# Alternate query tiles on the seven-tile cores, eight key blocks a step turned by TensorE late in the attention with Wo loads around them, and passes of four and five tiles

**Profiler page.** How to read it: one execution, slowest core, us unless ns; L and a number is a source line. 1 busy time by engine, 2 the same in 40 slices (tenths; PEclk the granted TensorE clock), 3 DMA queues, 4 the chain that set the end, 5 groups by cost and what they waited for, 6 DMA issues and landing times.

```text
span 2152.9 us, 43460 instructions; the slowest of 8 cores (2118.2 to 2152.9 us)
## 1 busy us (share of the span) xinstructions
PE 2046.1 (95%) x16800; PEld 1603.0 (74%) x16800; DVE 972.9 (45%) x2064; ACT 577.5 (27%) x853; POOL 242.1 (11%) x415
## 2 busy tenths in 40 slices
PE   4999999999999999999989949999999999999998
PEld 3888888885566656665555527888888888888887
DVE  0000000004788878888777845332323633333336
ACT  0000000003666666666556632000000410000002
POOL 3112222110100000000000000001000100110000
PEclk8999999999999999999999979999999999999999
DMA  9999998765999999999999788755666435556556
GB/s 156 168 168 167 168 173 148 131 119 76 146 155 154 158 157 147 152 144 158 128 134 140 116 140 194 158 118 118 139 125 96 71 62 87 90 93 106 89 90 274
DMA packets 411747, 291.41 MB, mean 135 GB/s; under 512 B 330896, under 2 KB 333072, under 8 KB 411024
## 3 DMA queue, kind: packets, MB, share of 16 engines
q0 software_dynamic: 75440, 174.19, 51.4%
q1 hardware_dynamic: 336096, 114.33, 30.4%
HBM read 367.20 MB, written 14.68 MB: 177 GB/s over the span
## 4 chain that ended last, share of the span: by engine, by line
PE 85%; DMA 6%; issue 4%; DVE 2%; SPq 1%; ACT 0%; POOL 0%; DVEq 0%; POOLq 0%; ACTq 0%
PE P L567 35%; PE P L473 15%; PE P L439 10%; PE P L442 10%; PE P L527 6%; PE P L498 6%; DMA arena<-arena 4%; DMA arena<-xs 2%; SPq L862 1%; PE P L513 1%; DVE arena L751 1%; PE P L605 1%; PE P L582 1%; DVE arena L827 1%; PE P L501 0%
## 5 line engine op out<-in xcount | busy, mean ns | idle before, releaser
L567 PE MATMUL P<-arena 128*128 128x256 bf16 x7168 | 803.1, 274 | 4.1 <-DMA arena<-wt 3.8
L567 PEld LDWEIGHTS P<-arena 128*128 128x128 bf16 x7168 | 702.9, 98 | 89.8 <-issue 5.2
L473 PE MATMUL P<-arena 128*128 128x384 bf16 (+1 forms) x2048 | 457.6, 353 | 0.8 <-DVE arena L735 0.8
L672 ACT ACTIVATE arena<-arena 128x1280 bf16<-128x1280 f32 (+6 forms) x224 | 376.9, 1683 | 285.9 <-DVE arena L755 210.6
L473 PEld LDWEIGHTS P<-arena 128*128 128x128 bf16 x2048 | 190.3, 98 | 156.9 <-issue 2.4
L807 DVE TENSOR_TENSOR arena<-P,arena 128x256 f32<-128x256 f32 x224 | 95.2, 425 | 465.5 <-PE P L567 235.6
L751 DVE TENSOR_SCALAR_CACHE_REDUCE arena<-P 128x768 f32<-128x768 f32 (+3 forms) x224 | 235.1, 1049 | 122.0 <-PE P L498 108.8
L439 PE MATMUL P<-arena 128*128 128x256 bf16 (+1 forms) x2112 | 251.0, 273 | 27.4 <-DMA arena<-xs 27.4
L755 DVE TENSOR_SCALAR_CACHE_REDUCE arena<-P,arena 128x640 f32<-128x640 f32 (+3 forms) x224 | 236.5, 1056 | 45.4 <-PE P L501 22.5
L442 PE MATMUL P<-arena 128*128 128x256 bf16 x2048 | 248.0, 274 | 0.0
L498 PE MATMUL P<-arena 128*128 128x512 bf16 (+3 forms) x896 | 231.8, 341 | 15.8 <-DVE arena L751 9.4
(11 more groups left out here) (45 smaller groups left out, 855.4 us busy)
## 6 DMA issues: line engine op xcount, KB each, us to landing
arena<-xs POOLq DMA_DIRECT2D x124, 512.0 KB, 22.4
arena<-wq POOLq DMA_DIRECT2D x128, 256.0 KB, 5.5
arena<-wo POOLq DMA_DIRECT2D x64, 512.0 KB, 10.7
arena<-wt POOLq DMA_DIRECT2D x64, 512.0 KB, 9.3
arena<-xo SPq DMA_DIRECT2D x56, 256.0 KB, 7.6
out<-arena SPq DMA_DIRECT2D x14, 768.0 KB, 5.0
arena<-wkv POOLq DMA_DIRECT2D x4, 1024.0 KB, 23.3
arena<-arena SPq DMA_TRANSPOSE x224, 5.5
```

The costliest lines, as they stand in the source:

```text
L473: mm = t.matmul(out, m.wq[h % NWQ][:, kc * 128:(kc + 1) * 128], m.x_own[:, r.run(c), kc, :], start=(kc == 0), stop=(kc == DC - 1))
L567: mm = t.matmul(out, m.ctx[:, kc, i * 128:(i + 1) * 128], m.ring[k % 2][:, kc * FW:(kc + 1) * FW], start=(kc == 0), stop=(kc == DC - 1 and ...
L672: sc.activation(m.p[h][d % 2][:, 0:nk * 128], m.s[h][:, 0:nk * 128], AF.Exp, bias=mx[:, col:col + 1], scale=-1.0, accum_out=ls[:, col:col ...
```

**Starting point.**

| what | value |
|---|---|
| time, median of 3 runs | 2153.32 us |
| time of the profiled execution | 2154.5 us |
| its span (core 7, slowest) | 2152.9 us |
| even cores (nine tiles) 0, 2, 4, 6 | 2121.0, 2118.2, 2119.7, 2123.9 us |
| odd cores (seven tiles) 1, 3, 5, 7 | 2150.4, 2147.7, 2143.3, 2152.9 us |
| core 7: TensorE busy | 2046.1 us (95%) |
| core 7, 1240 to 1275 us: TensorE busy, DMA share, granted clock | 8.92 of 35 us, 1.06, 0.66 |
| core 7, 1275 to 1318 us: the same | 33.35 of 43 us, 0.63, 0.88 |
| core 7, 1318 to 1360 us: the same | 42.00 of 42 us, 0.90, 1.00 |
| core 0: TensorE busy | 2001.0 us |

**Reference program.**

```python
# x [4, 2048, 4096]; 32 query heads of 128, 8 key/value heads, causal
q = x @ Wq; k, v = split(x @ Wkv)             # 4 query heads share one k and v
w = softmax(where(causal, -inf, q @ k.T) / sqrt(128))
x = layernorm(x + (w @ v) @ Wo + bo)
h = einsum('bsd,nrd->nbsr', x, lora_A)
x = layernorm(x + x @ W.T + bias + einsum('nbsr,nor->bso', h, lora_B * (2 * lora_weights)))
```

**Patch.** Seven-tile cores walk the tiles in the order 0, 6, 2, 4, 1, 5, 3 (before: 0 to 6), with the query projections in chunks (0, 2, 4, 6) and (1, 3, 5). In the last two pairs of heads on odd cores, and from the end of the query projections on even cores, TensorE turns up to eight key blocks of the second head's weights a step (before: four on odd cores, none on even ones). Block 0 of Wo goes to the query-weight buffers as they come free and not to the ring; its four loads and the first loads of block 1 are spread over steps, and the rest of block 1 and block 2 are held until the last transposing DMA has landed. The first 60 wide products are spread from the end of the query projections to the last step (before: in the last two steps). Nine-tile cores run passes of four and then five tiles with six row buffers (before: five and four, five buffers), so that tiles 4 and 5 of the second pass find rows of their own.

```diff
+        self.q_end = next(d for d in range(self.steps + 1) if self.q_done_before(d) >= len(self.q_tasks))
+        self.first_after = []
+        for c in range(4):
+            step = next(d for d in range(self.steps + 1) if self.q_done_before(d) >= self.first_freed(c))
+            self.first_after.append(self.piece0[step] + 2 * (c % 2))
+        self.ring_early = (2, 4) if p0 else (0, 1, 2, 3)
+        self.ring_after = [self.piece0[self.q_end + j] for j in self.ring_early]
+        first = self.steps - 2 * nt if p0 else self.q_end
+        self.npe_of = [min(8, self.nk(d) - 1) if d >= first else npe for d in range(self.steps)]
...
+    def first_home(self, c):
+        return self.off_wq + 8192 * ((H - 3 + c // 2) % NWQ) + 4096 * (c % 2)
...
-    Role(nt=9, p0=0, order=(0, 6, 3, 1, 7, 4, 2, 8, 5), chunks=((0, 6, 3), (1, 7, 4), (2, 8, 5)), passes=((0, 1, 2, 3, 4), (5, 6, 7, 8)),
+    Role(nt=9, p0=0, order=(0, 6, 3, 1, 7, 4, 2, 8, 5), chunks=((0, 6, 3), (1, 7, 4), (2, 8, 5)), passes=((0, 1, 2, 3), (4, 5, 6, 7, 8)),
...
-    Role(nt=7, p0=9, order=(0, 1, 2, 3, 4, 5, 6), chunks=((0, 1, 2, 3), (4, 5, 6)), passes=((0, 1, 2, 3, 4, 5, 6),),
+    Role(nt=7, p0=9, order=(0, 6, 2, 4, 1, 5, 3), chunks=((0, 2, 4, 6), (1, 3, 5)), passes=((0, 1, 2, 3, 4, 5, 6),),
...
+            for c in range(4):
+                g.wait_ge(S["t_q"], r.first_freed(c))
+                g.wait_ge(S["t_s"], r.first_after[c])
+                g.dma_start(out=m.first[c].rearrange("p (k w) -> p k w", k=8),
+                            in_=d_wo[0][:, 8 * c:8 * c + 8, :]).then_inc(S["wf%d" % c], 16)
+
             g.wait_ge(S["t_q"], len(r.q_tasks))
...
+                            if k == 1 and c < len(r.ring_early):
+                                g.wait_ge(S["t_s"], r.ring_after[c])
+                            if k == 1 and c == len(r.ring_early) or k == 2 and c == 0:
+                                last = r.steps - 1
+                                g.wait_ge(S["tr0%d" % (last % 2)], 16 * (last // 2 + 1))
+                                g.wait_ge(S["tr1%d" % (last % 2)], 16 * (last // 2 + 1))
...
-                for k in range(r.npe):
+                for k in range(r.npe_of[d]):
                     mm = t.transpose(turned_bank[:, k * 128:(k + 1) * 128],
...
-                    if d >= r.steps - 2:
-                        some(early[d - r.steps + 2], 30 // np_)
+                    if d >= r.q_end:
+                        fill = r.fill[d + 1 - r.q_end] - r.fill[d - r.q_end]
+                        some(early, (c + 1) * fill // np_ - c * fill // np_)
...
     def row_of(self, q, i):
-        return self.passes[q].index(i)
+        return i % self.nrow
```

More of the change, by code:

```diff
@@ L1 @@
+import itertools
 import numpy as np
@@ L52, in __init__ @@
         self.nt, self.p0, self.order, self.chunks, self.passes = nt, p0, order, chunks, passes
-        self.slots, self.nslot, self.lead, self.npe = slots, len(slots), lead, npe
+        self.slots, self.nslot, self.lead = slots, len(slots), lead
         self.nkb = p0 + nt
         self.lag, self.pt_at = lag, pt_at
+        self.ne = 2
         self.wq_gap = 3 if p0 else 2
@@ L85, in __init__ @@
         self.off_row = self.off_ring + 2 * SLOT
-        self.nrow = max(len(p) for p in passes)
+        self.nrow = 6 if len(passes) > 1 else nt
         after = self.off_row + self.nrow * 16384
@@ L96, in __init__ @@
         else:
-            self.off_lat, after = after, after + 8192
-            self.off_eye, after = after, after + 256
+            misc = self.tok * 64
+            self.off_lat, misc = misc, misc + 8192
+            self.off_eye, misc = misc, misc + 256
+            assert misc <= self.off_xm
             self.off_hb, after = after, after + self.tok * 2
@@ L146, in __init__ @@
                 self.wq_after[h, c] = min(at, self.piece0[self.steps])
+        self.q_end = next(d for d in range(self.steps + 1) if self.q_done_before(d) >= len(self.q_tasks))
[7 more added lines that the diff above has]
+        self.npe_of = [min(8, self.nk(d) - 1) if d >= first else npe for d in range(self.steps)]
+        self.turned = [0]
+        for d in range(self.steps):
+            self.turned.append(self.turned[-1] + (self.npe_of[d] > 0))
+        self.fill = [0]
+        for d in range(self.q_end, self.steps):
+            self.fill.append(self.ne * (DC - 2) * (d + 1 - self.q_end) // (self.steps - self.q_end))
         self.jobs = []
@@ L213, in pieces, with first_freed @@
         return [(h, k0, n) for h in range(2) for k0, n in ((0, a), (a, nk - a))]
+    def first_home(self, c):
+        return self.off_wq + 8192 * ((H - 3 + c // 2) % NWQ) + 4096 * (c % 2)
+    def first_freed(self, c):
+        return self.q_tasks.index((H - 3 + c // 2, len(self.chunks) - 1)) + 1
     def chunk_of(self, i):
@@ L244, in row_of, with use_of @@
     def row_of(self, q, i):
-        return self.passes[q].index(i)
+        return i % self.nrow
+    def use_of(self, q, i):
+        return i // self.nrow
 ROLES = (
-    Role(nt=9, p0=0, order=(0, 6, 3, 1, 7, 4, 2, 8, 5), chunks=((0, 6, 3), (1, 7, 4), (2, 8, 5)), passes=((0, 1, 2, 3, 4), (5, 6, 7, 8)),
+    Role(nt=9, p0=0, order=(0, 6, 3, 1, 7, 4, 2, 8, 5), chunks=((0, 6, 3), (1, 7, 4), (2, 8, 5)), passes=((0, 1, 2, 3), (4, 5, 6, 7, 8)),
          slots=(OFF_X0, 0, 16384), nsep=5, lead=168, npe=0, lag=3, pt_at=(0, 1, 8, 12, 17, 0, 5, 8, 17)),
-    Role(nt=7, p0=9, order=(0, 1, 2, 3, 4, 5, 6), chunks=((0, 1, 2, 3), (4, 5, 6)), passes=((0, 1, 2, 3, 4, 5, 6),),
+    Role(nt=7, p0=9, order=(0, 6, 2, 4, 1, 5, 3), chunks=((0, 2, 4, 6), (1, 3, 5)), passes=((0, 1, 2, 3, 4, 5, 6),),
          slots=(OFF_X0, 130048, 146432, 113664), nsep=1, lead=128, npe=4, lag=2, pt_at=None),
@@ L302, in build_nc @@
             + [f"xr{r}{c}" for r in range(7) for c in range(2)] + ["bb0", "bb1"]
-            + ["lat", "eye"] + [f"out{r}" for r in range(7)] + [f"outr{r}" for r in range(7)]
+            + ["wf0", "wf1", "wf2", "wf3", "lat", "eye"] + [f"out{r}" for r in range(7)] + [f"outr{r}" for r in range(7)]
             + ["t_kv", "t_q", "t_s", "t_pv", "t_t", "t_g", "t_w", "t_h", "t_y",
@@ L347, in __init__ @@
                 self.ring = [vbf(r.off_ring + s * SLOT, DC * FW) for s in range(2)]
+                self.first = [vbf(r.first_home(c), 8 * FW) for c in range(4)]
                 self.lora = [vbf(r.off_ring + s * SLOT + BLK, FW) for s in range(2)]
@@ L371, in pt, with wide @@
                 return vbf(r.off_pt + r.pt_at[d % r.nt] * 512, r.nk(d) * 256)
+            def wide(self, k, kc):
+                if k == 0:
+                    return self.first[kc // 8][:, kc % 8 * FW:(kc % 8 + 1) * FW]
+                return self.ring[k % 2][:, kc * FW:(kc + 1) * FW]
             def y(self, i, j):
@@ L414, in pool_program @@
                         k = r.block(q, ph, b)
+                        if k == 0:
+                            continue
                         src = d_wt[b] if ph else d_wo[b]
@@ L417, in pool_program @@
                         for c in range(4):
-                            if k >= 2 and c < 3:
+                            if k == 1 and c < len(r.ring_early):
[4 more added lines that the diff above has]
+                                g.wait_ge(S["tr1%d" % (last % 2)], 16 * (last // 2 + 1))
+                            if k >= 3 and c < 3:
                                 g.wait_ge(S["t_w"], 3 * (k - 2) + c + 1)
-                            if k >= 2 and c == 3:
+                            if k >= 3 and c == 3:
                                 g.wait_ge(S["t_g"], r.last_job(k - 2) + 1)
@@ L425, in pool_program @@
                             g.dma_start(out=m.lora[k % 2], in_=d_lbt[b]).then_inc(S["wl%d" % (k % 2)], 16)
-                        if k == 1:
+                        if k == 2:
                             g.wait_ge(S["t_pv"], r.steps)
@@ L505, in turn_p @@
             def turn_p(d):
-                if not r.npe:
+                if not r.npe_of[d]:
                     return
-                k0 = r.nk(d) - r.npe
+                k0 = r.nk(d) - r.npe_of[d]
                 t.wait_ge(S["v_p"], 2 * d + 2)
-                if d >= 1:
-                    t.wait_ge(S["a_t"], d)
-                for k in range(r.npe):
+                if r.turned[d]:
+                    t.wait_ge(S["a_t"], r.turned[d])
+                for k in range(r.npe_of[d]):
                     mm = t.transpose(turned_bank[:, k * 128:(k + 1) * 128],
@@ L521, in pv @@
                 t.wait_ge(S["tr1%d" % (d % 2)], 16 * (d // 2 + 1))
-                if r.npe:
-                    t.wait_ge(S["a_t"], d + 1)
+                if r.npe_of[d]:
+                    t.wait_ge(S["a_t"], r.turned[d + 1])
                 if d >= 1:
@@ L540, in bank_free @@
                         t.wait_ge(S["a_ctx"], r.steps)
-                    elif r.npe:
-                        t.wait_ge(S["a_t"], r.steps)
+                    else:
+                        t.wait_ge(S["a_t"], r.turned[r.steps])
```

(63 more changed lines are left out.)

**After the run.** Run time stayed within half a per cent, down by 0.39%.

The changed kernel takes 2146.32 us (median of 18 runs) against 2153.78 us for the kernel before, run beside it 18 times. The ratio is 0.9961, 95% interval [0.9945, 0.9976]: 0.4% faster, clear of noise, but about 8 us and not the 37 us of the prediction. Runs in which the cores of a die had a lower clock, up to 2478 us, are left out of every ratio and mean here.

The account below looks back on a forecast made before the run. The seven-tile cores set the end, with TensorE busy 95% on core 7, so only its pauses can be won: 2153 - 23.6 - 9 - 6 - 3 + 5.5 = 2116 us, 1.7% less, between 2100 and 2138.

Parts of the forecast that it names:

- The pause of 23.6 us at the end of the query projections: Product with v waits behind a transposing DMA while two blocks of Wo load; moving the loads saves nearly all 23.6 us.
- Steps that have room: Where the Wo loads were to move, or else behind the last transpose, to remove the 23.6 us pause.
- its way to the other side: Wo loads still collide with transposes, new waits inside pairs, four-tile first pass starves for weights: 2150 us or up to 2200.
- Waits for transposes inside the attention: Ten other transpose waits, 18.4 us together; alternating long and short tiles and more blocks on TensorE save 9 us.
- Stalls filled by the early wide products: 60 wide products spread over the last steps fill row-maximum stalls (9.4 us) and a ScalarE wait (3.2 us): 6 us saved.
- The clock, 3 us back: Sixteen products after the pause took 3.57 us against 1.91 at full clock; with neighbours 3 us return if TensorE stays busy.
- 56 more turned blocks: Extra blocks turned by TensorE, four more in each of 14 steps at 0.39 us, cost 5.5 us.
- Nine-tile cores at 2100 us: Waits for ScalarE (21.6 us) and rows at the change of passes (14.5 us) shrink by about half, so these cores end earlier.

**Why the prediction was wrong.**

It was 2116 us, 37 us less, between 2100 and 2138 (the terms as written add up to 2116.9). Measured were 2146 us, 0.4% less. The bound was seen rightly: the seven-tile (odd) cores set the end, TensorE is 95% busy there, and only its pauses can be won; the stretch behind the attention did not change (836.2 and 836.5 us on average). In what follows a pair of heads is seven steps, pairs are counted 0 to 15 and steps 0 to 111, and the time of a pair is the mean of the four seven-tile cores in one profiled run.

The main cause: TensorE waits for transposing DMAs, and these share the DMA engines with the loads of weights; on core 7 before the change the DMA share was 0.98 to 1.10 in every 100 us from 500 to 1200 us. Where the change put loads and transposes closer together there, new pauses came: pair 1 became 10.0 us longer and pair 14 9.4 us. The prediction took each pause away and put nothing where the work went. By stretch: for the last two pairs it had counted 27.1 us (23.6, 6 and 3, less 5.5), and they gave 10.4; for the pairs before them it had 9 us, and they gave 3.7. About 3 us more were lost because the slowest core moved away from the mean.

- **The pause of 23.6 us at the end of the query projections, counted as gone whole: the step that failed most.** It is gone where it was: the last pair fell from 74.3 to 54.5 us, and it stayed short with the old order of tiles (55.8) and with four blocks turned by TensorE (56.7), so the moved loads did it. But two of these loads, for block 0 of Wo, now start at step 99, 4 and 8 us behind the last load of query weights, and pair 14 rose from 48.3 to 57.7 us. With the loads held to two steps apart, the first of them 18 us behind, pair 14 took 49.2 us on all four cores, and transposes in that stretch landed in 4.5 us and not 12.5 (core 3); with only four blocks turned by TensorE it stayed at 58.3 us. So it is the place of the loads. "Steps that have room" was not read from the profile. The profile before showed both the full stretch and the room behind it (core 7; the stretch and its length, busy us of TensorE, its weight loads, VectorE, ScalarE and GpSimd, granted clock, DMA share, GB/s):

```profile
1100.00:1200.00 100.00, 93.98 (x622) 57.18 (x621) 75.48 (x161) 61.82 (x90) 7.69 (x14) 0.98 0.98 137
1200.00:1240.00 40.00, 39.22 (x265) 24.02 (x264) 31.89 (x68) 24.92 (x35) 0.00 (x0) 1.00 0.63 106
```

  The prediction did name a collision spread over more steps as its way to the other side, and that is what happened.
- **Waits for transposes inside the attention, 9 us off through alternating tiles: too high, and without its cost.** Pairs 12 and 13 became 10.3 us shorter, as meant, and pair 1 10.0 us longer; pairs 0 to 13 together gained 3.7 us. With the order alone put back pairs 12 and 13 took 109.0 us against 98.2, and pair 1 took 52.5 us against 59.5; with the query weights of three heads cut to an eighth pair 1 took 46.1 us with the new order. Why the start suffers is in part a reading: long and short tiles bring more blocks forward there (78 against 75 after six steps, and 52 against 46 after four), while query weights are loaded at their highest rate, ten loads in pair 1 against eight in most later ones. Yet the order earned its place: with it alone put back the kernel took 1.0026 of the time before, 14 us more than with it, so the other parts of the change gained nothing without it.
- **Stalls filled by the early wide products, 6 us: mis-sized.** On core 7 the waits for the row maximum fell from 14.5 us (9.4 and 5.1) to 8.9 us, which is 5.6 us, but those for ScalarE rose from 3.2 to 7.3 us, among them a new one of 2.4 us in front of the first early product, which waits for the last copy of query projections. Net 1.5 us.
- **The clock, 3 us back: right for that pause, and paid again elsewhere.** After the new pauses the products ran at half rate again: sixteen took 3.53 us against 1.91, which are the levels of 1.2 and 2.4 GHz. Step 7 on core 3 took 15.1 us, of which the wait was 5.3 us. By the page "TensorE: Matmul & The Clock Gate" of the Trainium skill, part 1, the array runs at half rate after idling and at the full rate once it is busy again; this trace agrees, with 1.91 and 3.53 us.
- **56 more turned blocks, 5.5 us against: too dear.** Eight blocks took 0.61 us and four 0.39, so 14 steps cost 3.1 us. They brought little: with four blocks put back the ratio to the kernel before was 0.9959, the same as 0.9961.
- **The slowest of four cores.** The prediction summed terms of core 7 and took them for the kernel. The odd cores gained 13.3 us on average in the profiled runs; but their pauses now fall more differently, and over all runs the slowest lies 6.8 us above the mean where it lay 3.1 to 3.6 us above before. The measured gain of 8 us is about the mean gain less that scatter.
- **Nine-tile cores at 2100 us: too low.** They ended near 2110 us. On core 0 the wait for ScalarE halved as forecast, 21.6 to 11.0 us; the wait at the change of passes, thought to halve too, went from 14.5 to 13.1 us. It did not matter.

On the mechanism, the section "SWDGE vs HWDGE vs iDMA" of the page "DMA: Bandwidth & Descriptors" of the Trainium skill says that DMAs issued by GpSimd and the transposes issued by the sync queue are served by the same engines. The runs agree: the weight loads alone, moved or cut, changed the landing of transposes from 12.5 to 4.5 us and from 9.0 to 4.0 us.

With both mends (loads two steps apart, eight blocks turned in the first two pairs too) the kernel took 2131.99 us, a ratio of 0.9908. That is inside the predicted range and still 16 us above the predicted time: the last pair took 58.9 us where it took 54.5 in the change, and pair 1 kept 53.3 us where it took 46.1 us with cut loads.

What stays open: the kernel with the old order put back took 1197.9 us to the start of pair 14 (mean of the odd cores), the kernel before 1189.8 us, although both give TensorE, the loads and the transposes of these cores the same work in the same order up to there. Differences of this size between runs of the same stretch bound what a single profile can say. The statements on pair 1 and on the place of the loads in pair 14 rest on kernels whose four cores agree. Pairs 12 and 13 took 98.2 to 103.9 us in the six profiled kernels with the new order and 108.5 and 109.0 in the two with the old one, so the 10.3 us above are the upper end of that gain. Pairs 2 to 11 took 472.6 to 478.7 us in the six and 478.2 and 482.4 in the two: the order seems to win some us there as well, which was not tested by itself. How much of the total each mend gives is not settled either, from three and four runs.

**What to carry to other kernels.**

When a burst of loads is moved out of the way of transfers that the critical path waits for, read the DMA share and the landing times of the very steps that it is moved to. Here loads moved into a stretch with a share of 0.98 took the pause along, and 40 us with a share of 0.63 lay just behind it. A share near 1 is a warning and no proof: TensorE never stood in a 10 us stretch with a share of 1.15, where transposes landed in 5.0 us (median). Count the pauses of a schedule by the step and on every core, not as a sum over the span: a reordering can win ten microseconds late and lose them early. With the slowest of several cores as the metric, a change that scatters pauses loses part of what it wins on average.

**What was not expected of the hardware.**

- On core 3 transposing DMAs landed in 4.0 to 4.5 us (medians) beside few or small loads, and in 9.0 to 12.5 us beside several loads of 256 and 512 KB. A wait of 5.3 us in front of one product on core 3 came with a step of 15.1 us, 8 us more than the 7.1 to 7.2 us of the same place in pairs 11 to 14: the granted clock was 0.79 in the stretch with the pause and 0.87 in the next.
- At the full clock eight transposes on TensorE in a row took 0.61 us and four 0.39 us: the second four cost 0.22 us. After a pause eight took 1.03 us.
- One program's odd cores ended between 2120.0 and 2152.2 us over 15 runs of the changed kernel, with clocks of 0.984 to 0.991.
